# Rest of layer 1: the next group's residual, normalisation and first feed-forward product placed between floors and lines

## The chip, the cores and the metric

One Trainium2 chip, one of its cores. The metric is the device time of one execution in microseconds, the median of several runs. A profile of one execution gives, for each engine, the start and length of every instruction, and the clock that TensorE was granted.

The engines run side by side, each through its own queue in order: TensorE (PE: products and transposes; PEld: its weight loads), VectorE (DVE), ScalarE (ACT), GpSimd (POOL) and SyncE (SP), which starts the transfers. They meet at semaphores.

## The reference

The reference runs a perceiver of two layers on 16 sequences of 64 tokens of width 128. Each layer is a cross attention to a context of 1601 rows, an attention and a feed-forward step, each added to its input. The change lies in the last two steps of layer 1:

```python
xs = shift of x by one token;  xm = x * time_mix + xs * (1 - time_mix)   # x normalised
k = exp(min(xm @ Wk.T, 60));  v = xm @ Wv.T;  r = xm @ Wr.T
wkv, sum_k = decaying sums over the tokens before, of k * v and of k
x = x + (sigmoid(r) * wkv / sum_k) @ Wo.T
h = round256(layernorm(x) @ w1 + b1)
h = round256(piecewise_linear_gelu(h))          # 32 segments of 1/4 on [-4, 4]
x = x + round256(h @ w2 + b2)
```

## The kernel before, in words

The kernel runs cross attention 0, the rest of layer 0, cross attention 1 and the rest of layer 1 one after the other. Only the last, `rest_of_layer_1`, is touched. It takes the 1024 tokens in GROUPS = 4 groups of 256 (DUET = 2 tiles of 128 rows). There is no planner: each engine's block lists its steps by hand, and the order of those lists is the order of the queue.

The steps of a group n, with the line of the main instruction:

- TensorE. `turn` (L2069) transposes the normalised rows. `keys_gates_values` (L2078 to L2084) makes keys, gates and values with six 128x256 products. `project` (L2091) applies Wo. `hide` transposes the second normalisation (L2097), waits for its copy and makes the four blocks of hidden rows (L2103). `sum_up` (L2114) makes the second feed-forward product, in two halves, each after its half of val; its second tile is in the bank into which `hide` transposes.
- ScalarE. `place` (L2144) copies the transposed rows. `keys_and_gates` (L2148, L2149) makes Exp and Tanh. `present` (L2153) scales the keys of the present token into k_first. `hidden_rows` copies the transposed rows (L2158) and adds the bias to the four blocks (L2161). `curve` (L2166, L2167) makes two Gelus for half of the blocks. Two one-column activations stand where the tables for Gelu and Exp are to be loaded (L2189, L2194).
- VectorE. `products` (L2258, L2261) caps the keys and multiplies by the values. `decayed` runs the scan (L2265), then low from k_first (L2268), top, the reciprocal (L2271) and the gate. `mixed` (L2279) makes rwkv. `residual` (L2283) adds the projection and takes mean and spread. `normalise` (L2243). `floors` (L2290 to L2294) rounds half of the hidden rows and finds their segment. `lines` (L2300 to L2307) makes half of the piecewise line, val. `outputs` (L2312 to L2317) adds the second product's bias, rounds and adds the residual.
- GpSimd makes the root of each spread (L2204, L2206). SyncE stores each group's two tiles after `outputs` (L2058).

After a start that brings group 0 to its rwkv, VectorE's round for group n is residual(n), products(n+1), outputs(n-1), normalise(n), decayed(n+1), floors(n, 0), mixed(n+1), floors(n, 1), lines(n, 0), lines(n, 1). TensorE's round is hide(n), project(n+1), keys_gates_values(n+2), turn(n+3), sum_up(n). ScalarE's is present(n+1), the switch to Gelu, hidden_rows(n), curve(n, 0), curve(n, 1), the switch to Exp, keys_and_gates(n+2), place(n+3). So a group's floors wait for its own normalisation and hidden rows in the same round:

```python
dve.wait_ge(s.h_done, FF_BLOCKS * n + 2 * i + 2)     # floors(n, i)
dve.wait_ge(s.k_first, n + 1)                        # decayed(n), ahead of low
pe.wait_ge(s.val_rounded, 2 * n + i + 1)             # sum_up(n), half i
```

Of the kernel before, what the change touches and what calls it, by code (L numbers as in the profile page):

```python
# [19 lines left out]
ACT = mybir.ActivationFunctionType  # L20
# [5 lines left out]
P = 128  # L26
# [1965 lines left out]
def rest_of_layer_1(nc, g, dram, out):  # L1992
# [10 lines left out]
    with ExitStack() as ctx:  # L2003
# [6 lines left out]
        raw, mix, decay_in, first_in, w1, b1, w2, b2 = g.rest_1  # L2010
        w_mix, w_unmix, w_o = sb("w_mix", [P, 3, D]), sb("w_unmix", [P, 3, D]), sb("w_o", [P, D])
        unmix, decay, first, tiny = sb("unmix", [P, 1]), sb("decay", [P, 1]), sb("first", [P, 1]), sb("tiny", [P, 1])
        to_left, to_right, seen = sb("to_left", [P, 1]), sb("to_right", [P, 1]), sb("seen", [P, 1])
        decay_rows = sb("decay_rows", [P, 2 * SEQS, SEQ + 1])
        half = sb("half", [P, DUET])
        stats_a, spread_a, var_a, rstd_a, norm_a = (each("a" + n, shape) for n, shape in (
# [44 lines left out]
        @block.tensor  # L2061
        def _(pe):

            def turn(n):
                pe.wait_ge(s.a_norm, n + 1)
                if n > 0:
                    pe.wait_ge(s.xp_done, n)
                for t in range(DUET):
                    tr = nc.tensor.transpose(turn_ps[:, P * t:P * t + P], norm_a[n][:, t], ident)  # L2069
                tr.then_inc(s.turned, 1)  # L2070

            def keys_gates_values(n):
                pe.wait_ge(s.xp_done, n + 1)
                now, before = xp[n][:, :, 1:SEQ + 1], xp[n][:, :, 0:SEQ]
                if n > 0:
                    pe.wait_ge(s.gated, n)
                for i, w in ((0, 0), (1, 2)):
                    nc.tensor.matmul(seqs(kr_ps, i), w_mix[:, w], now, start=True, stop=False)  # L2078
                    mm = nc.tensor.matmul(seqs(kr_ps, i), w_unmix[:, w], before, start=False, stop=True)  # L2079
                mm.then_inc(s.kr_done, 1)  # L2080
                if n > 0:
                    pe.wait_ge(s.kv_done, n)
                nc.tensor.matmul(seqs(v_ps, 0), w_mix[:, 1], now, start=True, stop=False)
                nc.tensor.matmul(seqs(v_ps, 0), w_unmix[:, 1], before, start=False, stop=True).then_inc(s.v_done, 1)  # L2084

            def project(n):
                pe.wait_ge(s.rwkv_done, n + 1)
                if n > 0:
                    pe.wait_ge(s.x5_done, n)
                for t in range(DUET):  # L2090
                    mm = nc.tensor.matmul(proj_ps[:, P * t:P * t + P], flat(rwkv[n])[:, P * t:P * t + P], w_o[:], start=True, stop=True)  # L2091
                mm.then_inc(s.projected, 1)

            def hide(n):
                pe.wait_ge(s.b_norm, n + 1)
                for t in range(DUET):
                    tr = nc.tensor.transpose(turn2_ps[:, P * t:P * t + P], norm_b[n][:, t], ident)  # L2097
                tr.then_inc(s.turned2, 1)
                pe.wait_ge(s.xn_copied, n + 1)
                for m in range(FF_BLOCKS):  # L2100
                    if m % 2 == 0 and n > 0:
                        pe.wait_ge(s.h_done, FF_BLOCKS * (n - 1) + m + 2)
                    mm = nc.tensor.matmul(h_ps[m // 2][:, m % 2], w1[:, P * m:P * m + P], xn_t[n][:], start=True, stop=True)  # L2103
                    if m % 2 == 1:
                        mm.then_inc(s.hidden, 1)

            def sum_up(n):
                if n > 0:
                    pe.wait_ge(s.o_done, n)
                for i in range(2):  # L2110
                    pe.wait_ge(s.val_rounded, 2 * n + i + 1)
                    for t in range(DUET):
                        for m in (2 * i, 2 * i + 1):
                            mm = nc.tensor.matmul(out_rows[t], val[n][:, m, P * t:P * t + P], w2[:, m], start=(m == 0),  # L2114
                                                  stop=(m == FF_BLOCKS - 1))
                mm.then_inc(s.final, 1)

            for i in range(4):
                tr = nc.tensor.transpose(h_ps[0][:].rearrange("p m q -> p (m q)")[:, P * i:P * i + P], raw[:, i, :], ident)
            tr.then_inc(s.raw_turned, 1)  # L2120
            pe.wait_ge(s.edges, 2 * GROUPS)
            turn(0)
            pe.wait_ge(s.w_mixed, 3)
            keys_gates_values(0)
            turn(1)
            keys_gates_values(1)
            turn(2)
            project(0)
            for n in groups:
                hide(n)  # L2130
                if n < last:
                    project(n + 1)
                if n + 2 <= last:
                    keys_gates_values(n + 2)
                if n + 3 <= last:
                    turn(n + 3)
                sum_up(n)

        @block.scalar
        def _(act):  # L2140

            def place(n):
                act.wait_ge(s.turned, n + 1)
                nc.scalar.activation(xp[n][:, :, 1:SEQ + 1], seqs(turn_ps, 0), ACT.Copy).then_inc(s.xp_done, 1)  # L2144
# [6 lines left out]
            def present(n):  # L2151
                act.wait_ge(s.k_done, n + 1)
                nc.scalar.activation(k_first[n][:], kv[n][:, SEQS:2 * SEQS, 1:SEQ + 1], ACT.Identity, bias=tiny[:],  # L2153
                                     scale=first[:]).then_inc(s.k_first, 1)

            def hidden_rows(n):
                act.wait_ge(s.turned2, n + 1)
                nc.scalar.activation(xn_t[n][:], turn2_ps[:, 0:WIDE], ACT.Copy).then_inc(s.xn_copied, 1)  # L2158
                for m in range(FF_BLOCKS):
                    act.wait_ge(s.hidden, 2 * n + m // 2 + 1)  # L2160
                    nc.scalar.activation(h[n][:, m], h_ps[m // 2][:, m % 2], ACT.Identity, bias=b1[:, m:m + 1]).then_inc(s.h_done, 1)  # L2161
# [21 lines left out]
            present(0)  # L2183
            keys_and_gates(1)
            place(2)
            for n in groups:
                if n < last:
                    present(n + 1)
                nc.scalar.activation(seen[:], tiny[:], ACT.Gelu)  # L2189
                hidden_rows(n)  # L2190
                curve(n, 0)
                curve(n, 1)
                if n + 2 <= last:
                    nc.scalar.activation(seen[:], tiny[:], ACT.Exp)  # L2194
                    keys_and_gates(n + 2)
                if n + 3 <= last:
                    place(n + 3)

        @block.gpsimd
        def _(pool):  # L2200
# [27 lines left out]
        def _(dve):  # L2228
# [11 lines left out]
            def normalise(n, rows, spread, rstd, norm, rstd_done, norm_done):  # L2240
                dve.wait_ge(rstd_done, n + 1)
                for t in range(DUET):
                    op = ts(norm[n][:, t], rows[:, t], spread[n][:, t, 0:1], rstd[n][:, t:t + 1], ALU.subtract, ALU.mult)  # L2243
                op.then_inc(norm_done, 1)
# [10 lines left out]
            def products(n):  # L2255
                keys = kv[n][:, SEQS:2 * SEQS, 1:SEQ + 1]
                dve.wait_ge(s.k_exp, n + 1)
                ts(keys, k_raw[n][:], K_CEILING, None, ALU.min).then_inc(s.k_done, 1)  # L2258
                dve.wait_ge(s.v_done, n + 1)
                dve.wait_ge(s.k_done, n + 1)  # L2260
                tt(kv[n][:, 0:SEQS, 1:SEQ + 1], keys, seqs(v_ps, 0), ALU.mult).then_inc(s.kv_done, 1)  # L2261
# [14 lines left out]
            def mixed(n):  # L2276
                dve.wait_ge(s.inverse, n + 1)
                dve.wait_ge(s.ratio, n + 1)
                tt(rwkv[n][:], top[n][:], low[n][:], ALU.mult).then_inc(s.rwkv_done, 1)  # L2279

            def residual(n):
                dve.wait_ge(s.projected, n + 1)
                tt(flat(x5[n]), proj_ps[:, 0:WIDE], rows_in(n).rearrange("p m q -> p (m q)"), ALU.add).then_inc(s.x5_done, 1)  # L2283
                dve.wait_ge(s.x5_done, n + 1)
                spread_of(n, x5[n], stats_b, spread_b, s.b_stats, s.b_spread)
# [42 lines left out]
            dve.wait_ge(s.decay_done, 1)  # L2328
            decayed(0)
            mixed(0)  # L2330
            for n in groups:
                residual(n)
                if n < last:
                    products(n + 1)
                if n > 0:
                    outputs(n - 1)
                normalise(n, x5[n], spread_b, rstd_b, norm_b, s.b_rstd, s.b_norm)
                if n < last:
                    decayed(n + 1)
                floors(n, 0)  # L2340
                if n < last:
                    mixed(n + 1)
                floors(n, 1)
                lines(n, 0)
                lines(n, 1)
            outputs(last)


# [408 lines left out]
```

## Time and profile before

| | |
|---|---|
| median of 3 runs | 1681.71 us (1681.11 to 1683.48) |
| the profiled execution's own time | 1684.89 us |
| its span, first to last instruction | 1683.0 us |
| granted TensorE clock, mean over the span | 0.975 |
| busy over the span | PE 94%, PEld 84%, DVE 75%, ACT 57%, POOL 42% |
| the stage of the change | about 1598 to 1683 us of the span |

In a row of the timeline the first number is the start in us from the span's start, the second the time from the first start to the last end of the instructions that it merges (x2, x4), then engine, line, operation, output and inputs. A bracket at the end is the time that the engine sat idle before, and what ended it. Instructions on VectorE and ScalarE overlap a little at their ends, so the next may start before the one in front has ended. The granted clock is 1.00 at TensorE's upper level of 2.4 GHz and 0.50 at its lower level of 1.2 GHz; a mean between them is a mixture. All names of this stage begin with d_; d_turn_ps stands for both banks into which is transposed.

### The profile page before, as it was taken

The numbers are of one execution on the slowest core, as the hardware profiler recorded it, in microseconds if no ns is written. First come the engines' busy times: TensorE is split into PE (matmuls) and PEld (weight loads), VectorE is DVE, ScalarE is ACT, GpSimd is POOL, SyncE is SP. The second block draws the span as 40 slices with busy tenths as digits, with TensorE's granted clock in tenths as the row PEclk, the third lists the DMA queues.
The fourth block names the chain that finished last, engine by engine and source line by source line (L and its number), as shares of the span: only waits on it lengthen the run. The fifth ranks groups of instructions, "written<-read, shape, count | busy, mean of one in ns | idle before, by whom it ended". The sixth has DMA issues, their size and how long they took to land. (4 is left out here: it accounts for less than half of the span.)

```text
span 1683.0 us, 34753 instructions
## 1 busy us (share of the span) xinstructions
PE 1578.0 (94%) x13494; PEld 1406.1 (84%) x13494; DVE 1261.1 (75%) x2816; ACT 957.8 (57%) x1788; POOL 699.3 (42%) x962
## 2 busy tenths in 40 slices
PE   6999999999997899799999999999999999999864
PEld 4777777777776788689999999999999999999843
DVE  7677777777773788578788788777887877777587
ACT  3566666666663334366566566565666666656452
POOL 3132232222301354166646655474656564661110
PEclk9999999999998899999999999999999999999985
DMA  6543563644520012300000000010100010100000
GB/s 165 126 109 99 118 169 80 137 99 102 116 60 24 1 51 95 110 32 14 33 22 32 25 23 33 21 33 14 34 20 33 14 33 20 34 1 2 1 3 10
DMA packets 32547, 90.40 MB, mean 54 GB/s; under 512 B 8536, under 2 KB 17408, under 8 KB 32384
## 3 DMA queue, kind: packets, MB, share of 16 engines
q1 hardware_dynamic: 32384, 88.18, 19.8%
q8 instruction: 107, 1.75, 0.4%
q14 instruction: 56, 0.46, 0.1%
HBM read 39.90 MB, written 8.91 MB: 29 GB/s over the span
## 5 line engine op out<-in xcount | busy, mean ns | idle before, releaser
L385 DVE TENSOR_TENSOR c_p_lo<-c_turn_ps,c_p_hi 128x512 fp32r<-128x512 f32 x384 | 264.4, 689 | 143.1 <-ACT c_p_hi L336 136.2
L336 ACT ACTIVATE c_p_hi<-c_turn_ps 128x512 fp32r<-128x512 f32 x384 | 228.1, 594 | 242.0 <-PE c_turn_ps L248 241.0
L1055 DVE TENSOR_REDUCE a_chunk_max<-a_side_ps 128x1 f32<-128x512 f32 (+1 forms) x416 | 260.6, 665 | 89.8 <-PE a_side_ps L799 89.1
L354 ACT ACTIVATE c_prob<-c_score_ps,c_neg_max 128x836 f32<-128x836 f32 (+1 forms) x256 | 245.2, 958 | 29.8 <-DVE c_neg_max L423 26.7
L376 DVE TENSOR_REDUCE c_chunk_max<-c_score_ps 128x1 f32<-128x836 f32 (+2 forms) x384 | 256.9, 721 | 3.5 <-PE c_score_ps L278 3.5
L248 PE MATMUL c_turn_ps<-consts,c_prob 128*128 128x128 f32 (+1 forms) x1792 | 244.3, 274 | 6.7 <-DVE c_p_lo L385 6.4
L966 ACT ACTIVATE a_prob<-a_st_ps 128x1024 f32<-128x1024 f32 (+1 forms) x224 | 214.0, 958 | 59.4 <-PE a_st_ps L783 59.2
L248 PEld LDWEIGHTS c_turn_ps<-consts,c_prob 128*128 128x128 f32 (+1 forms) x1792 | 207.0, 140 | 25.1 <-DVE c_p_lo L385 12.7
L799 PE MATMUL a_side_ps<-a_stack,a_q_bd 96*128 96x512 f32 (+1 forms) x512 | 160.5, 390 | 12.0 <-DVE a_q_bd L1065 3.0
L783 PE MATMUL a_st_ps<-a_q_bd,a_stack 100*128 100x256 f32 (+1 forms) x832 | 151.7, 302 | 1.3 <-DVE a_q_bd L1065 1.2
L2529 POOL CAST c_rden_hi<-c_rden 128x4 fp32r<-128x4 f32 x32 | 6.0, 187 | 353.7 <-DVE c_rden L399 353.7
L2519 PE MATMUL c_pv_ps<-c_p_hi,first_v_lo 128*128 128x256 f32 (+1 forms) x448 | 131.7, 294 | 0.0
L2519 PE MATMUL c_pv_ps<-c_p_hi,c_v_lo 128*128 128x256 f32 (+1 forms) x448 | 130.1, 290 | 0.0
L2521 PE MATMUL c_pv_ps<-c_p_lo,first_v_hi 128*128 128x256 f32 (+1 forms) x448 | 126.5, 282 | 0.0
L2520 PE MATMUL c_pv_ps<-c_p_hi,first_v_hi 128*128 128x256 f32 (+1 forms) x448 | 126.4, 282 | 0.0
L2521 PE MATMUL c_pv_ps<-c_p_lo,c_v_hi 128*128 128x256 f32 (+1 forms) x448 | 124.8, 279 | 0.0
L2520 PE MATMUL c_pv_ps<-c_p_hi,c_v_hi 128*128 128x256 f32 (+1 forms) x448 | 124.8, 279 | 0.0
L783 PEld LDWEIGHTS a_st_ps<-a_q_bd,a_stack 100*128 100x128 f32 (+1 forms) x832 | 116.0, 188 | 9.7 <-issue 4.7
L832 PE MATMUL a_pv_ps<-a_prob,a_val 128*17 128x128 f32 (+1 forms) x3328 | 116.2, 274 | 0.7 <-ACT a_prob L966 0.6
L799 PEld LDWEIGHTS a_side_ps<-a_stack,a_q_bd 96*128 96x128 f32 x512 | 83.6, 191 | 39.1 <-DVE a_chunk_max L1055 25.0
L832 PEld LDWEIGHTS a_pv_ps<-a_prob,a_val 128*17 128x17 f32 (+1 forms) x3328 | 79.5, 97 | 41.2 <-issue 37.4
L278 PE MATMUL c_score_ps<-first_x_hi,first_q_hi 128*128 128x418 f32 (+2 forms) x256 | 99.2, 388 | 5.7 <-PEq L69 2.9
(391 smaller groups left out, 3783.1 us busy)
## 6 DMA issues: line engine op xcount, KB each, us to landing
a_stack<-a_k_hi SPq DMA_DIRECT2D x128, 200.1 KB, 4.1
a_stack<-a_k_lo SPq DMA_DIRECT2D x64, 200.1 KB, 4.2
a_ctx<-in_ctx_dram SPq DMA_DIRECT2D x16, 768.0 KB
ctx_rows<-in_ctx_dram SPq DMA_DIRECT2D x16, 768.0 KB
c_q_raw<-absorbed_queries SPq DMA_DIRECT2D x15, 512.0 KB, 3.3
absorbed_queries<-b_q_out SPq DMA_DIRECT2D x8, 512.0 KB, 3.1
absorbed_queries<-last_queries SPq DMA_DIRECT2D x8, 512.0 KB, 3.1
w<-in_L_ffn_w_dram SPq DMA_DIRECT2D x2, 512.0 KB
```

The costliest lines, as they stand in the source:

```text
L248: last = nc.tensor.transpose(turn_ps[c % 2][0:rows, P * i:P * i + P], prob[(s - 1) % 2][:, col:col + rows], ident)
L336: last = nc.scalar.activation(p_hi[u][:, 4 * c:4 * c + 4, P * j:P * j + P], turn_ps[c % 2][:].rearrange("p (t q) -> p t q", t=4), ACT.Copy)
L354: nc.scalar.activation(prob[s % 2][:, probs_of[c]], score_ps[:, cols], ACT.Exp, bias=neg_max[:, s % 2:s % 2 + 1], accum_out=sums[:, (s // ...
L376: nc.vector.reduce_max(chunk_max[:, s % 2, c:c + 1], score_ps[:, maxima_of[c]], AX_X).then_inc(chunk_max_done, 1)
L385: last = nc.vector.tensor_tensor(p_lo[u][part], turn_ps[c % 2][:].rearrange("p (t q) -> p t q", t=4), p_hi[u][part].bitcast(F32), ALU.subt ...
L783: last = nc.tensor.matmul(st_ps[t % 2][0:rows, i, 256 * v:256 * v + 256], stack[:, m, 2 * u + v, col:col + rows], q_bd[m][:, 2 * u + v].re ...
L799: return nc.tensor.matmul(out, q_bd[m][0:ONES_AT, v, 2 * (j % 2):2 * (j % 2) + 2, :].rearrange("p h q -> p (h q)"), stack[0:ONES_AT, m, v, ...
L966: nc.scalar.activation(out, scores, ACT.Exp).then_inc(exp_done, 1)
L1055: nc.vector.reduce_max(out, rows, AX_X).then_inc(side_taken, 1)
L2519: nc.tensor.matmul(out, v_lo, lay.own.p_hi[u][0:rows, i, :], start=(i == 0), stop=False)
L2520: nc.tensor.matmul(out, v_hi, lay.own.p_hi[u][0:rows, i, :], start=False, stop=False)
L2521: last = nc.tensor.matmul(out, v_hi, lay.own.p_lo[u][0:rows, i, :], start=False, stop=(i == LAT))
```

## The change

Group n+1's residual moves behind floors(n, 1), its normalisation between the two lines of group n, and its `hide` and `hidden_rows` in front of `sum_up(n)` and behind `keys_and_gates(n+2)`. products and decayed of group n+2 move to the end of the round, present(n+2) behind hidden_rows(n+1). Each table switch writes a column of its own of `seen`; the fourth switch to Gelu, which loaded no table, is gone.

```diff
--- before.py
+++ after.py
@@ -2010,7 +2010,7 @@
         raw, mix, decay_in, first_in, w1, b1, w2, b2 = g.rest_1
         w_mix, w_unmix, w_o = sb("w_mix", [P, 3, D]), sb("w_unmix", [P, 3, D]), sb("w_o", [P, D])
         unmix, decay, first, tiny = sb("unmix", [P, 1]), sb("decay", [P, 1]), sb("first", [P, 1]), sb("tiny", [P, 1])
-        to_left, to_right, seen = sb("to_left", [P, 1]), sb("to_right", [P, 1]), sb("seen", [P, 1])
+        to_left, to_right, seen = sb("to_left", [P, 1]), sb("to_right", [P, 1]), sb("seen", [P, 2 * GROUPS])
         decay_rows = sb("decay_rows", [P, 2 * SEQS, SEQ + 1])
         half = sb("half", [P, DUET])
         stats_a, spread_a, var_a, rstd_a, norm_a = (each("a" + n, shape) for n, shape in (
@@ -2126,14 +2126,16 @@
             keys_gates_values(1)
             turn(2)
             project(0)
+            hide(0)
             for n in groups:
-                hide(n)
                 if n < last:
                     project(n + 1)
                 if n + 2 <= last:
                     keys_gates_values(n + 2)
                 if n + 3 <= last:
                     turn(n + 3)
+                if n < last:
+                    hide(n + 1)
                 sum_up(n)
 
         @block.scalar
@@ -2183,18 +2185,22 @@
             present(0)
             keys_and_gates(1)
             place(2)
+            present(1)
+            nc.scalar.activation(seen[:, 0:1], tiny[:], ACT.Gelu)
+            hidden_rows(0)
             for n in groups:
-                if n < last:
-                    present(n + 1)
-                nc.scalar.activation(seen[:], tiny[:], ACT.Gelu)
-                hidden_rows(n)
                 curve(n, 0)
                 curve(n, 1)
                 if n + 2 <= last:
-                    nc.scalar.activation(seen[:], tiny[:], ACT.Exp)
+                    nc.scalar.activation(seen[:, 2 * n + 1:2 * n + 2], tiny[:], ACT.Exp)
                     keys_and_gates(n + 2)
                 if n + 3 <= last:
                     place(n + 3)
+                if n < last:
+                    hidden_rows(n + 1)
+                if n + 2 <= last:
+                    present(n + 2)
+                    nc.scalar.activation(seen[:, 2 * n + 2:2 * n + 3], tiny[:], ACT.Gelu)
 
         @block.gpsimd
         def _(pool):
@@ -2328,21 +2334,26 @@
             dve.wait_ge(s.decay_done, 1)
             decayed(0)
             mixed(0)
+            residual(0)
+            products(1)
+            normalise(0, x5[0], spread_b, rstd_b, norm_b, s.b_rstd, s.b_norm)
+            decayed(1)
             for n in groups:
-                residual(n)
-                if n < last:
-                    products(n + 1)
-                if n > 0:
-                    outputs(n - 1)
-                normalise(n, x5[n], spread_b, rstd_b, norm_b, s.b_rstd, s.b_norm)
-                if n < last:
-                    decayed(n + 1)
                 floors(n, 0)
                 if n < last:
                     mixed(n + 1)
                 floors(n, 1)
+                if n < last:
+                    residual(n + 1)
+                if n > 0:
+                    outputs(n - 1)
                 lines(n, 0)
+                if n < last:
+                    normalise(n + 1, x5[n + 1], spread_b, rstd_b, norm_b, s.b_rstd, s.b_norm)
                 lines(n, 1)
+                if n + 2 <= last:
+                    products(n + 2)
+                    decayed(n + 2)
             outputs(last)
```

## Rows read from the trace of the kernel before

**Rows 1.** Windows: stretch, us, busy of PE, PEld, DVE, ACT, POOL, then PEclk.
```profile
1630.00:1645.00 15.00, 9.50 (x42) 7.06 (x42) 14.28 (x31) 7.71 (x16) 0.22 (x1) 0.89 0.04 10
1645.00:1660.00 15.00, 7.82 (x23) 5.60 (x23) 14.16 (x28) 6.52 (x13) 0.71 (x1) 0.53 0.03 9
1660.00:1675.00 15.00, 7.39 (x22) 5.46 (x23) 9.13 (x23) 4.50 (x9) 0.93 (x2) 0.50 0.03 9
```

**Rows 2.** Timeline of VectorE, last rounds: start, us, what, idle before it.
```profile
1651.22 0.43 DVE L2290 TENSOR_SCALAR d_h<-d_h 128x512 f32<-128x512 f32 x1 [0.25 <-ACT d_h L2161]
...
1662.03 0.29 DVE L2312 TENSOR_TENSOR d_x<-d_out_ps,b 128x128 f32<-128x128 f32 x1 [1.03 <-PE d_turn_ps L2114]
...
1668.02 0.43 DVE L2290 TENSOR_SCALAR d_h<-d_h 128x512 f32<-128x512 f32 x1 [4.20 <-ACT d_h L2161]
...
1671.26 0.68 DVE L2300 TENSOR_TENSOR d_g_right<-d_g_right,d_g_left 128x512 f32<-128x512 f32 x1
...
1678.68 0.29 DVE L2312 TENSOR_TENSOR d_x<-d_out_ps,b 128x128 f32<-128x128 f32 x1 [2.17 <-PE d_turn_ps L2114]
```

**Rows 3.** The same view, groups 0 to 2: where each step starts.
```profile
1605.57 0.29 DVE L2258 TENSOR_SCALAR d_kv<-d_k_raw 128x256 f32<-128x256 f32 x1 [1.42 <-ACT d_k_raw L2148]
...
1606.51 1.24 DVE L2265 TENSOR_TENSOR_SCAN d_past<-d_decay_rows,d_kv 128x520 f32<-128x520 f32 x1
...
1622.20 0.68 DVE L2300 TENSOR_TENSOR d_g_right<-d_g_right,d_g_left 128x512 f32<-128x512 f32 x1
...
1624.79 0.68 DVE L2300 TENSOR_TENSOR d_g_right<-d_g_right,d_g_left 128x512 f32<-128x512 f32 x1
...
1627.37 0.42 DVE L2283 TENSOR_TENSOR d_x<-d_proj_ps,x_tok 128x256 f32<-128x256 f32 x1
...
1628.51 0.26 DVE L2258 TENSOR_SCALAR d_kv<-d_k_raw 128x256 f32<-128x256 f32 x1
...
1629.21 0.28 DVE L2312 TENSOR_TENSOR d_x<-d_out_ps,b 128x128 f32<-128x128 f32 x1
...
1630.40 0.60 DVE L2243 TENSOR_SCALAR d_bnorm<-d_x,d_bspread,d_brstd 128x128 f32<-128x128 f32 x2
...
1630.91 1.23 DVE L2265 TENSOR_TENSOR_SCAN d_past<-d_decay_rows,d_kv 128x520 f32<-128x520 f32 x1
...
1632.92 1.75 DVE L2271 RECIPROCAL d_low<-d_low 128x256 f32<-128x256 f32 x1
```

**Rows 4.** Timeline of TensorE: a run of mixing products, and two hides.
```profile
1606.64 0.70 PE L2078 MATMUL d_kr_ps<-d_xp,d_w_mix 128*128 128x256 f32 x2 [0.47 <-ACT d_xp L2144]
...
1608.04 0.60 PE L2079 MATMUL d_kr_ps<-d_xp,d_w_unmix 128*128 128x256 f32 x2
...
1623.96 0.38 PE L2069 MATMUL d_turn_ps<-consts,d_anorm 128*128 128x128 f32 x2
...
1631.05 0.44 PE L2097 MATMUL d_turn_ps<-consts,d_bnorm 128*128 128x128 f32 x2 [2.38 <-DVE d_bnorm L2243]
...
1631.96 3.47 PE L2103 MATMUL d_h_ps<-d_xn_t,w 128*128 128x256 f32 x8 [0.47 <-ACT d_xn_t L2158]
...
1647.08 0.69 PE L2097 MATMUL d_turn_ps<-consts,d_bnorm 128*128 128x128 f32 x2 [2.38 <-DVE d_bnorm L2243]
...
1648.24 3.78 PE L2103 MATMUL d_h_ps<-d_xn_t,w 128*128 128x256 f32 x8 [0.47 <-ACT d_xn_t L2158]
```

**Rows 5.** Timeline of ScalarE: present, switch to Gelu, last hidden rows.
```profile
1628.81 0.60 ACT L2153 ACTIVATE d_k_first<-d_kv,d_tiny,d_first 128x256 f32<-128x256 f32 x1 [3.54 <-DVE d_kv L2258]
...
1629.42 1.28 ACT L2189 ACT_TABLE_LOAD   x1
...
1635.47 0.84 ACT L2161 ACTIVATE d_h<-d_h_ps,b 128x256 f32<-128x256 f32 x2 [0.87 <-PE d_h_ps L2103]
...
1652.06 0.84 ACT L2161 ACTIVATE d_h<-d_h_ps,b 128x256 f32<-128x256 f32 x2 [0.87 <-PE d_h_ps L2103]
```

**Rows 6.** Windows of 2 us, TensorE alone: stretch, us, busy, PEclk.
```profile
1632.00:1634.00 2.00, 2.00 (x6) 0.58 0.04 11
```

## The prediction

> **What bounds the kernel now.** The change touches the last stage alone, so I read that stage first in stretches of 15 us, engine by engine [rows 1]. From 1630 to 1645 us VectorE is busy 14.28 of 15 us and TensorE 9.50; from 1660 to 1675 us VectorE falls to 9.13 and TensorE to 7.39. So VectorE's queue sets the pace while two groups overlap, and in the last 25 us neither engine does: there one chain runs from engine to engine. The granted TensorE clock is 0.89 in the mean of the first of these stretches, 0.53 and 0.50 in the two from 1645 us on. Of TensorE's two levels, 1.2 and 2.4 GHz, that means the lower one almost throughout from 1645 us.
>
> Next I read VectorE's own timeline for its idle time [rows 2]. After the second half of group 0's floors it waits four times for more than a tenth of a microsecond: 0.25 us for group 2's hidden rows, 1.03 us for the second product of group 2, 4.20 us for group 3's hidden rows, 2.17 us for the last product. Together **7.65 us**. The waits ahead of that point stay: up to floors(0, 1) the change leaves the order of every engine as it is. What VectorE computes is the same, instruction for instruction; so the change is worth the difference of these waits.
>
> **What moves.** On VectorE, residual(n+1) comes before lines(n, 0) and normalise(n+1) between the two lines, instead of after both; products and decayed for group n+2 go behind the lines; outputs(n-1) stay behind the residual. On TensorE, hide(n+1) is put ahead of sum_up(n). On ScalarE, hidden_rows(n+1), present(n+2) and the switch to Gelu follow keys_and_gates(n+2). GpSimd and the store queue keep their order.
>
> **VectorE's slots** [rows 3], start to start: residual 1.14 us (1627.37 to 1628.51), a pair of products 0.70 (1628.51 to 1629.21), outputs 1.19 (1629.21 to 1630.40), normalise 0.51 (1630.40 to 1630.91) with its result 0.60 after its start, lines 2.59 (1622.20 to 1624.79), the scan 1.23. A scan that follows its own products directly costs 0.94 from their start (1605.57 to 1606.51), 0.24 more than the slot of 0.70; this happens for groups 2 and 3. **Cost: 0.48 us.**
>
> Call T the end of normalise(n+1). Lines(n, 1) start 0.09 before T, products(n+2) at T + 2.50, and after 0.94, 1.23 and 0.04 us for a dependent start the scan's result can be used at **T + 4.71**. For group 1, residual at 1622.20, lines at 1623.34 and normalise at 1625.93 put T at 1626.53.
>
> **The new wait: k_first.** decayed(n+2) needs k_first(n+2), and present(n+2) is now queued on ScalarE behind all four rows of hidden_rows(n+1). Behind decayed's wait stands all that VectorE still has to do. With TensorE at the lower level, the last hidden row ended 5.87 us after normalise (1647.03 to 1652.90), and 5.31 us when the level fell inside the product and came back (1631.00 to 1636.31) [rows 4, 5]; from 1632 to 1634 us the clock was 0.58 in the mean [rows 6]. No hide ran at the upper level, so I build that end: 0.96 us from normalise to the product [rows 4], two of four 128x256 products that took 2.00 us at the upper level (1606.64 to 1608.64) and the other two, so 2.00, then 0.03 and 0.84 for the last two rows: 3.83. Adding present's 0.60 [rows 5], k_first comes at T + 4.43, 5.91 or 6.47; the wait is **0, 1.20 or 1.76 us for each of groups 2 and 3**.
>
> I take 0 for both. In the trace the level fell around the hides of groups 1 and 2 when TensorE had only short sum_up products behind it, with an idle time of 2.38 us before the hide [rows 4]. Now each of these two hides follows project and keys_gates_values. That is a run without a pause until 1624.34 before hide(1), at 1626.58, so 2.24 us idle; and sum_up(n) follows the hide at once. The weak spot is hide(2), where the idle time is longer: after mixed(2) stand half of both floors (some 1.6 of 3.24 [rows 2]), 1.14, 1.19, 2.59 and 0.60 us on VectorE, 7.1 us, against some 3.2 us of TensorE work (six products of 0.43 and the short ones of project), so about 3.9 us. The Trainium skill's page "TensorE: Matmul & The Clock Gate", section "What's actually happening", says that the lower level is the default, that activity releases it, and that the point of the change differs from run to run; by that rule the price above is paid in some runs, and the trace, with both 3.47 and 3.78 us for the same product, agrees.
>
> The switch to Gelu, 1.28 us and a short activation [rows 5], now starts when k_first is out. Nothing asks for Gelu until decayed, whose reciprocal alone takes 1.75 us [rows 3], and the first floors are done: **0**. If that cover went, some 1.5 us per group would show. The number of switches stays at five. keys_and_gates(n+2) and place(n+3) keep their place behind the curves, and products(2) is asked for 0.52 us later than before (1629.03 against 1628.51): 0. Each switch writes a column of its own, so no write waits for another. The stores of groups 0 to 2 leave later by a round, but group 2's outputs still stand two lines (over 5 us) ahead of the end: 0.
>
> **What is left of 4.20 us.** floors(3, 0) come in VectorE's queue at T + 2.50, for lines(2, 1) are now between them and normalise(3). The hidden rows are there 4.20 us after normalise at the lower level [rows 2] and 0.96 + 1.14 + 0.03 + 0.84 = 2.97 at the upper (1.14 is 2.00 less two products of 0.43). So **1.70 us** remains, or 0.47. I take 1.70: nothing but project(3) runs on TensorE in the 7 us before.
>
> **sum_up(2) now waits for hide(3).** outputs(2) stand 3.24 us after the start of floors(3, 0) (1668.02 to 1671.26 [rows 2]), at T + 7.44. hide(3) ends at T + 4.99 [rows 4], and both halves of sum_up(2) then run: at the lower level twice some 2.1 us (the last wait of 2.17 is one half), up to T + 9.2, a wait of 1.8; at the upper half of that, T + 7.1, no wait. I take **0**: eight products without a pause follow the hide, and in the row of 3.47 us the level rose before such a run was over. outputs(0) and outputs(1) are asked for about 8 us after their hide: 0. **The last product** keeps its 2.17 us; at the upper level it would be 1.1.
>
> **Sum.** New waits 0.48 + 0 + 0 + 1.70 + 0 + 2.17 = 4.35 against 7.65: **-3.3 us**. The profiled execution took 1684.89 us for a span of 1683.0, 3.18 over the median of 1681.71; its span would be 1679.7 and its time 1681.6. From the median: **1678.4 us**. All terms at their low ends give 0 + 0 + 0 + 0.47 + 0 + 1.1 = 1.57, so -6.1 (1675.6); all at their high ends 0.48 + 1.76 + 1.76 + 1.70 + 1.8 + 2.17 = 9.67, so +2.0 (1683.7). A measurement of this kernel can tell about 0.2% from no change, 3.4 us; the forecast lies on that line.
>
> **Rivals.**
> - *k_first takes the place of the wait removed, once or twice*: for it, the long idle time before hide(2) and that every hide so far ran mostly at the lower level; against it, the work just before. 1.20 us for one group gives 1679.6, for both 1680.8. Chance 0.25.
> - *TensorE keeps the upper level into group 3*: project(3), hide(3) and sum_up(2) are closer together. The wait for the hidden rows is between 0.47 and 1.70 and the last product between 1.1 and 2.17; halfway this is 1.2 us better, 1677.2; at the ends 1676.1. Chance 0.25.
> - *Slower*: TensorE sits at the lower level from keys_gates_values(2) on. At half the speed that run (six products of 0.43 us, the short ones of project, the transposes: an estimated 3.5 us) takes as much again, hide(1) begins 1.5 us behind normalise(1), k_first(2) comes 1.76 + 1.5 us late and k_first(3) 1.76, and outputs(2) wait 1.8: 0.48 + 3.26 + 1.76 + 1.70 + 1.8 + 2.17 = 11.2, so +3.5, 1685.2. It decides from the point where hidden_rows(1) end later than T + 4.1. In the trace the two transposes right behind that run took 0.38 us against 0.69 at the lower level [rows 4], so the run was at the upper, which speaks against it. By the Trainium skill's page "TensorE: Matmul & The Clock Gate" the lower level is the default to which a stretch of little work falls back; the trace agrees from 1645 us on, with 0.53 [rows 1]. Chance 0.05.
> - *The order changes nothing in the end*: what floors(3) gain, outputs(2) give back (1.8) with k_first twice: between 1680 and 1682. Chance 0.03.
>
> **How the numbers follow.** The forecast's case has 0.42, its own range 1677.6 to 1679.4, somewhat under half of it beyond -3.4 us. Faster: 0.18 of this case, 0.25 of the upper level, 0.01 of the rest: 0.44. Slower, the one mechanism: 0.04. Same: the remaining 0.52. The range runs from the upper-level case, 1675.9, to the k_first case with the spread of the runs before (1681.11 to 1683.48) on it, 1681.8.
>
> **What would show it.** Right: no wait above 0.2 us at decayed(2) and decayed(3), about 1.7 at floors(3, 0), none at outputs(2), 2.2 at the last outputs. Wrong: a wait of 1.2 or more for k_first (term of the hide's level), a wait at outputs(2) (sum_up behind hide), a gap before curve(1, 0) after the Gelu switch (cover), or new idle time ahead of floors(0, 1), where I expect none.

## The result, and the profile after

Over 20 runs each, the changed kernel took 1679.18 us in the median (1674.45 to 1684.92) and the kernel before 1684.78 (1679.77 to 1689.82). The ratio is **0.997, with a 95% interval of 0.996 to 0.9981**: 5.1 us less, between 3.2 and 6.7. It is faster, by somewhat more than the 3.3 us forecast, and so on the other side of the line of 0.2% on which the forecast lay. A second set of ten runs gave 0.9978 (0.9968 to 0.9988), 3.7 us.

A whole execution moves by several microseconds in stages that nobody touched. So the profiles are compared by the stage itself, from the start of group 0's rwkv to the end of VectorE's last instruction. First the kernel before, then the one after, VectorE's timeline:

```profile
1610.65 0.42 DVE L2279 TENSOR_TENSOR d_rwkv<-d_top,d_low 128x256 f32<-128x256 f32 x1
...
1679.53 0.43 DVE L2317 TENSOR_TENSOR d_x<-d_x 128x256 f32<-128x256 f32 x1
```

```profile
1606.67 0.43 DVE L2285 TENSOR_TENSOR d_rwkv<-d_top,d_low 128x256 f32<-128x256 f32 x1
...
1625.92 1.24 DVE L2271 TENSOR_TENSOR_SCAN d_past<-d_decay_rows,d_kv 128x520 f32<-128x520 f32 x1
1627.20 0.42 DVE L2274 TENSOR_TENSOR d_low<-d_k_first,d_past 128x256 f32<-128x256 f32 x1
...
1642.11 1.24 DVE L2271 TENSOR_TENSOR_SCAN d_past<-d_decay_rows,d_kv 128x520 f32<-128x520 f32 x1
1643.39 0.42 DVE L2274 TENSOR_TENSOR d_low<-d_k_first,d_past 128x256 f32<-128x256 f32 x1
...
1659.15 0.43 DVE L2296 TENSOR_SCALAR d_h<-d_h 128x512 f32<-128x512 f32 x1 [1.62 <-ACT d_h L2163]
...
1662.21 0.28 DVE L2318 TENSOR_TENSOR d_x<-d_out_ps,b 128x128 f32<-128x128 f32 x1
...
1670.81 0.29 DVE L2318 TENSOR_TENSOR d_x<-d_out_ps,b 128x128 f32<-128x128 f32 x1 [2.17 <-PE d_turn_ps L2114]
...
1671.67 0.43 DVE L2323 TENSOR_TENSOR d_x<-d_x 128x256 f32<-128x256 f32 x1
```

Before, the stage is 1679.96 - 1610.65 = 69.31 us, after 1672.10 - 1606.67 = **65.43 us**: 3.88 less. Of the four waits of [rows 2], the 0.25 and the 1.03 us are gone, 4.20 became 1.62, and 2.17 stayed. Low follows the scan at once for groups 2 and 3: there is no wait for k_first. Outputs(2) at 1662.21 wait for nothing.

TensorE's and ScalarE's timelines of the changed kernel answer to [rows 4] and [rows 5]:

```profile
1622.64 0.44 PE L2097 MATMUL d_turn_ps<-consts,d_bnorm 128*128 128x128 f32 x2 [2.21 <-DVE d_bnorm L2249]
1623.55 2.00 PE L2103 MATMUL d_h_ps<-d_xn_t,w 128*128 128x256 f32 x8 [0.47 <-ACT d_xn_t L2160]
...
1631.87 1.22 PE L2091 MATMUL d_proj_ps<-d_w_o,d_rwkv 128*128 128x128 f32 x4 [4.54 <-DVE d_rwkv L2285]
1632.88 1.06 PE L2078 MATMUL d_kr_ps<-d_xp,d_w_mix 128*128 128x256 f32 x2
...
1638.82 0.44 PE L2097 MATMUL d_turn_ps<-consts,d_bnorm 128*128 128x128 f32 x2 [2.09 <-DVE d_bnorm L2249]
1639.73 1.99 PE L2103 MATMUL d_h_ps<-d_xn_t,w 128*128 128x256 f32 x8 [0.47 <-ACT d_xn_t L2160]
...
1656.17 3.36 PE L2103 MATMUL d_h_ps<-d_xn_t,w 128*128 128x256 f32 x8 [0.47 <-ACT d_xn_t L2160]
1659.37 0.61 PE L2114 MATMUL d_out_ps<-w,d_val 128*128 128x128 f32 x4
```

```profile
1626.31 0.60 ACT L2155 ACTIVATE d_k_first<-d_kv,d_tiny,d_first 128x256 f32<-128x256 f32 x1
1626.92 1.28 ACT L2203 ACT_TABLE_LOAD   x1
...
1630.79 0.72 ACT L2168 ACTIVATE d_g_left<-d_left,d_to_left 128x512 f32<-128x512 f32 x1 [2.36 <-DVE d_left L2298]
```

The hides of groups 1 and 2 take 2.00 and 1.99 us where they took 3.47 and 3.78: they run at the upper level. In front of group 2's, project(2) and the mixing products begin at the lower level, behind 4.54 us of idle time: 1.22 and 1.06 us where the same rows take 0.71 and 0.60 at the upper. Group 3's hide begins at the lower level. After the switch to Gelu ScalarE sits idle for 2.36 us before anyone asks for a Gelu.

### The profile page after: what moved, and what is told of

It is laid out like the page before. It is cut to its first block and busy times, and to the rows that moved or that the text cites. A ratio compares the mean times of both kernels' runs of the same rounds, so it can differ in the third digit from the quotient of the medians.

```text
span 1675.2 us, 34752 instructions
## 1 busy us (share of the span) xinstructions
PE 1568.1 (94%) x13494; PEld 1401.0 (84%) x13494; DVE 1261.4 (75%) x2816; ACT 958.5 (57%) x1787; POOL 699.7 (42%) x962
```

## The experiments

All are versions of this stage. The stage's length is taken as above; the waits are VectorE's, behind the first two of some 0.80 and 0.45 us, which every version has. Each line has one profile. The two of the changed kernel differ by 0.73 us, since their hides of groups 0 and 3 ran at different levels (3.30 and 3.36 us against 3.78 and 3.78); a smaller difference between two lengths is not read from the lengths alone.

| version | ratio to before (95%) | stage, us | floors(3, 0) | last outputs | other waits over 0.2 us |
|---|---|---|---|---|---|
| before | 1 | 69.31 | 4.20 | 2.17 | 0.25, 1.03 |
| changed | 0.997 (0.996 to 0.9981) | 65.43 | 1.62 | 2.17 | none |
| changed, second set | 0.9978 (0.9968 to 0.9988) | 66.16 | 1.62 | 2.17 | 0.26, 0.30 |
| handover to group 3 alone | 0.9973 (0.9964 to 0.9982) | 66.29 | 1.62 | 2.17 | 0.25, 0.26, 0.28 |
| groups 1 and 2 alone | 0.9995 (0.9982 to 1.0008) | 69.27 | 4.20 | 2.17 | 1.03 |
| sum_up in front of hide | 1.0062 (1.0045 to 1.0078) | 77.81 | 6.01 | 1.84 | 0.23, k_first 3.36 and 4.71 |
| outputs late alone | 0.9993 (0.998 to 1.0005) | 69.36 | 3.01 | 2.17 | 0.26, 0.26, root 0.43, 0.44, 1.14 |
| hide's products twice | 1.003 (1.0019 to 1.0042) | 73.27 | 3.31 | 2.17 | 1.29, k_first 3.23 and 1.57 |
| present in front of hidden rows | 0.9978 (0.9963 to 0.9993) | 66.30 | 1.62 | 2.17 | 0.23, 0.27 |
| filler before hide(3) and sum_up(3) | 0.9964 (0.995 to 0.9977) | 63.51 | 0.42 | 1.25 | 0.25 |
| normalisation before both lines | 0.9962 (0.995 to 0.9974) | 63.88 | none | 2.13 | 0.21 |
| the same, with filler before sum_up(3) | **0.9951 (0.9937 to 0.9964)** | **63.08** | none | 1.25 | 0.25 |

**The changed kernel again.** No edit.

> The changed kernel itself, as the measure for the runs beside it. Theory (the wait of group 3 for its hidden rows shrinks, nothing new appears): 3 to 5 us under the kernel before; in the profile 1.6 us at floors(3, 0), 2.2 us at the last outputs, no wait at decayed(2), decayed(3) and outputs(2). Rival (k_first takes the place of the wait in some runs): a wait of 1.2 us at decayed(2) or decayed(3), and 1 to 2 us under the kernel before.

Measured: 0.9978, and the waits of the theory but for one. Outputs(2), for which none was expected, waited 0.30 us, for hide(3) was at the lower level throughout (3.78 us). No wait for k_first.

**Which handover holds the gain?** Two versions divide the change: one interleaves group 3 alone, the other groups 1 and 2 alone. In the first, VectorE's loop is that of before with these lines changed (hide and hidden_rows moved to match). Here and below, steps that stand one to a line in the code are run together on one line, and some conditions on n are left out:

```diff
-                residual(n); products(n + 1); outputs(n - 1); normalise(n, ...); decayed(n + 1)
+                if n < last: (the same line)
                 floors(n, 0); mixed(n + 1); floors(n, 1)
+                if n == last - 1: residual(last)
+                if n == last: outputs(last - 1)
                 lines(n, 0)
+                if n == last - 1: normalise(last, ...)
                 lines(n, 1)
```

> The order of before, with the interleaving for group 3 alone (residual(3) behind floors(2, 1), normalise(3) between the lines of group 2, hide(3) and hidden_rows(3) moved to match, outputs(2) behind floors(3, 1)). Theory (only the handover to group 3 held a wait; the rounds before it were full already): the whole gain of the change, within 1 us: about 1.6 us of wait at floors(3, 0), none at outputs(2), the 0.25 us at floors(2, 0) stays; 3 to 5 us under before. Rival (the gain comes from every round, by TensorE's work standing closer together and its clock): at least half of the gain is missing, 0 to 2 us under before.

> The changed kernel, with the handover to group 3 put back as it was before (residual(3), outputs(2) and normalise(3) behind both lines of group 2, hide(3) behind sum_up(2)); the interleaving stays for groups 1 and 2. Theory (the gain is that of the last handover, the rounds before it were full): the 1.03 us at outputs(2) and the 4.20 us at floors(3, 0) are back, no wait at floors(2, 0); within 1 us of the kernel before. Rival (each round has its share): 1.5 us or more under before.

Measured: 0.9973 and 0.9995. VectorE in the version with group 3 alone, and TensorE's hides of groups 1 and 2 in it:

```profile
1652.41 0.43 DVE L2295 TENSOR_SCALAR d_h<-d_h 128x512 f32<-128x512 f32 x1 [0.26 <-ACT d_h L2163]
...
1664.29 0.43 DVE L2295 TENSOR_SCALAR d_h<-d_h 128x512 f32<-128x512 f32 x1 [1.62 <-ACT d_h L2163]
...
1667.88 0.29 DVE L2317 TENSOR_TENSOR d_x<-d_out_ps,b 128x128 f32<-128x128 f32 x1 [0.28 <-PE d_turn_ps L2114]
```

```profile
1633.04 3.58 PE L2103 MATMUL d_h_ps<-d_xn_t,w 128*128 128x256 f32 x8 [0.47 <-ACT d_xn_t L2160]
...
1649.42 3.78 PE L2103 MATMUL d_h_ps<-d_xn_t,w 128*128 128x256 f32 x8 [0.47 <-ACT d_xn_t L2160]
```

VectorE with groups 1 and 2 alone:

```profile
1665.44 0.29 DVE L2320 TENSOR_TENSOR d_x<-d_out_ps,b 128x128 f32<-128x128 f32 x1 [1.03 <-PE d_turn_ps L2114]
...
1671.43 0.43 DVE L2298 TENSOR_SCALAR d_h<-d_h 128x512 f32<-128x512 f32 x1 [4.20 <-ACT d_h L2165]
```

The gain lies in the handover to the last group: alone it takes 3.02 us off the stage, the other two together 0.04, and the whole change 3.88 and 3.15. In the rounds before the last VectorE had other work while a hide ran, so that two slow hides (3.58 and 3.78 us) cost the first version no more than 0.26 us, at group 2's floors. Two fast ones (1.99 us each) gained the second nothing in all: the 0.25 us that it saves there go into the scans that now follow their own products (0.28 us, see below). The rival of a share for each round falls.

**TensorE's order.** The changed kernel with two lines of TensorE's loop exchanged:

```diff
-                if n < last: hide(n + 1)
                 sum_up(n)
+                if n < last: hide(n + 1)
```

> The changed kernel, with sum_up(n) put back in front of hide(n+1) on TensorE; nothing else differs. Theory (hide(n+1) in front of sum_up(n) is the part that makes the rest of the change possible, for hide is then held until lines(n, 1) are done, some 3.8 us later): k_first comes 3.5 to 5 us late for groups 2 and 3, floors(3, 0) wait 5 to 6.5 us; 10 to 14 us over the changed kernel and 6 to 10 over before. Rival (TensorE's order is of no weight, since its queue has idle time in every round): within 1 us of the changed kernel.

Measured: 1.0062, a stage of 77.81 us, 8.5 over before and about 12 over the changed kernel. Its waits on VectorE, then TensorE from the second half of sum_up(0) to hide(1):

```profile
1635.31 0.42 DVE L2274 TENSOR_TENSOR d_low<-d_k_first,d_past 128x256 f32<-128x256 f32 x1 [3.36 <-ACT d_k_first L2155]
...
1656.16 0.43 DVE L2274 TENSOR_TENSOR d_low<-d_k_first,d_past 128x256 f32<-128x256 f32 x1 [4.71 <-ACT d_k_first L2155]
...
1676.32 0.43 DVE L2296 TENSOR_SCALAR d_h<-d_h 128x512 f32<-128x512 f32 x1 [6.01 <-ACT d_h L2163]
```

```profile
1630.00 0.71 PE L2114 MATMUL d_out_ps<-w,d_val 128*128 128x128 f32 x4 [1.86 <-DVE d_val L2313]
...
1630.99 0.38 PE L2097 MATMUL d_turn_ps<-consts,d_bnorm 128*128 128x128 f32 x2
1631.85 1.99 PE L2103 MATMUL d_h_ps<-d_xn_t,w 128*128 128x256 f32 x8 [0.47 <-ACT d_xn_t L2160]
```

sum_up(n) waits for the end of lines(n, 1); what is queued behind it waits too, though its own input is there: normalise(1) had ended at 1627.36, 3.63 us before hide(1) began. The clock is not the cause, for this hide ran at the upper level (1.99 us), and hide(2) nearly so (2.43). The moved hide is what makes the rest of the change pay.

**One part alone: outputs(n-1) behind floors(n, 1)**, all else as before.

```diff
-                if n > 0: outputs(n - 1)
                 normalise(n, ...); decayed(n + 1); floors(n, 0); mixed(n + 1); floors(n, 1)
+                if n > 0: outputs(n - 1)
                 lines(n, 0)
```

> The order of before, with one part of the change alone: outputs(n-1) behind floors(n, 1) in place of ahead of normalise(n). Theory (the 1.03 us at outputs(2) is one term, the 4.20 us at floors(3, 0) another): normalise(3) no longer waits for sum_up(2), outputs(2) go behind floors(3, 1) without a wait, but floors(3, 0) still wait a whole hide chain of some 4.2 us: about 1 us under before. Rival (outputs in front of the normalisation were the whole obstacle): 3 us or more under before.

Measured: 0.9993 (0.998 to 1.0005), a stage of 69.36 us, no gain where 1 us was expected. The ratio cannot tell 1 us from none; the rows can. VectorE, then hide(3) on TensorE:

```profile
1631.22 0.60 DVE L2243 TENSOR_SCALAR d_bnorm<-d_x,d_bspread,d_brstd 128x128 f32<-128x128 f32 x2 [0.43 <-POOL d_brstd L2206]
...
1664.70 0.60 DVE L2243 TENSOR_SCALAR d_bnorm<-d_x,d_bspread,d_brstd 128x128 f32<-128x128 f32 x2 [1.14 <-POOL d_brstd L2206]
...
1668.31 0.43 DVE L2290 TENSOR_SCALAR d_h<-d_h 128x512 f32<-128x512 f32 x1 [3.01 <-ACT d_h L2161]
```

```profile
1666.27 1.99 PE L2103 MATMUL d_h_ps<-d_xn_t,w 128*128 128x256 f32 x8 [0.47 <-ACT d_xn_t L2158]
```

The theory overlooked that outputs covered GpSimd's root. Without them normalise waits 0.43 and 0.44 us for groups 1 and 2, which had been free, and 1.14 for group 3. That fact decides where outputs stand in the versions below. Here hide(3) came right behind sum_up(2) and ran at the upper level: floors(3, 0) then waited 3.01 us, against 2.97 worked out for it. At the lower level this wait was 4.20 us, so by these rows the version owes 1.2 us to the clock, and without them it would have been slower than before.

**The room in front of k_first.** Each product of a hide is issued twice, so TensorE does more work than is needed:

```diff
                 for m in range(FF_BLOCKS):
...
-                    mm = nc.tensor.matmul(h_ps[m // 2][:, m % 2], w1[...], xn_t[n][:], start=True, stop=True)
+                    for _ in range(2):
+                        mm = nc.tensor.matmul(h_ps[m // 2][:, m % 2], w1[...], xn_t[n][:], start=True, stop=True)
```

> The changed kernel, with each of the four products of every hide issued twice; nothing else differs. Theory (k_first is ready 0.28 us before decayed can use it, when the hide runs at the upper level, and floors(3, 0) wait for the first two hidden rows): the longer product adds 1.7 us at the upper level, so decayed(2) and decayed(3) each wait 1.2 to 1.6 us, more at the lower level; floors(3, 0) wait 1.7 us more, 3.3 in all; floors(0, 0) some 1.7 to 3.4 us more; 6 to 9 us over the changed kernel. Rival (the round has slack behind the hide): no wait at decayed, and only floors(0, 0) and floors(3, 0) longer, 3 to 5 us over the changed kernel.

Measured: 1.003, a stage of 73.27 us, 7.1 to 7.8 over the changed kernel. VectorE, then TensorE's hides of groups 1 and 2:

```profile
1638.15 0.43 DVE L2275 TENSOR_TENSOR d_low<-d_k_first,d_past 128x256 f32<-128x256 f32 x1 [3.23 <-ACT d_k_first L2156]
...
1655.86 0.43 DVE L2275 TENSOR_TENSOR d_low<-d_k_first,d_past 128x256 f32<-128x256 f32 x1 [1.57 <-ACT d_k_first L2156]
...
1673.32 0.43 DVE L2297 TENSOR_SCALAR d_h<-d_h 128x512 f32<-128x512 f32 x1 [3.31 <-ACT d_h L2164]
```

```profile
1630.38 0.44 PE L2097 MATMUL d_turn_ps<-consts,d_bnorm 128*128 128x128 f32 x2 [2.21 <-DVE d_bnorm L2250]
1631.30 5.39 PE L2104 MATMUL d_h_ps<-d_xn_t,w 128*128 128x256 f32 x16 [0.47 <-ACT d_xn_t L2161]
...
1650.68 3.72 PE L2104 MATMUL d_h_ps<-d_xn_t,w 128*128 128x256 f32 x16 [0.47 <-ACT d_xn_t L2161]
```

With hide(2) at the upper level (3.72 us, 1.73 more than 1.99) the wait is 1.57, so the room is 0.16 us, close to the 0.28 of the forecast; with hide(1) partly at the lower level it is 3.23. k_first stands on the edge: it costs nothing only as long as the hides of groups 1 and 2 run fast. And that is not certain. From project(1) to hide(1) TensorE's list is that of the changed kernel, and the idle time is the same 2.21 us; yet the granted clock fell from 1.00 to 0.50 between 1631.2 and 1631.4, as the hide began, and stayed there until 1634.6. A hide of single products would have met this fall too, since it came with the first product.

**present in front of hidden_rows on ScalarE.** The changed kernel, with two steps exchanged (the Gelu switch stays behind both):

```diff
+                if n + 2 <= last: present(n + 2)
                 if n < last: hidden_rows(n + 1)
-                if n + 2 <= last: present(n + 2)
```

> The changed kernel, with present(n+2) in front of hidden_rows(n+1) on ScalarE, so that k_first no longer waits for the hidden rows; nothing else differs. Theory (with the hide at the upper level k_first came in time, and floors(n+1, 0) have some 2 us of slack for hidden rows that come later): the stage within 0.5 us of the changed kernel, no wait at decayed(2) and decayed(3). Rival (k_first costs the changed kernel time in most runs): 1 to 2.5 us under it. Other rival (the copy of the normalised rows now waits for the products of the group behind, and with it hide): waits at floors(1, 0) and floors(2, 0), 1 us or more over it.

Measured: 0.9978, a stage of 66.30 us, 0.87 over the first profile of the changed kernel (0.5 was expected at most) and 0.14 over the second. No wait at decayed(2) and decayed(3), nor at floors(1, 0) and floors(2, 0), although hide(2) ran at the lower level there:

```profile
1643.93 0.69 PE L2097 MATMUL d_turn_ps<-consts,d_bnorm 128*128 128x128 f32 x2 [3.64 <-DVE d_bnorm L2250]
1647.62 3.78 PE L2103 MATMUL d_h_ps<-d_xn_t,w 128*128 128x256 f32 x8 [3.00 <-ACT d_xn_t L2160]
```

The other rival's mechanism is there, for hide(1) and hide(2) waited 3.25 and 3.00 us for their copies (0.47 us in the other versions), but VectorE waited for neither. In this order one slow hide(2) cost nothing; that makes it the safer of the two as far as one profile shows, and not faster.

**Is it the clock that leaves 1.6 and 2.2 us?** Fillers are 128x256 products into the bank of turn, which nobody reads by then:

```diff
+                if n == last - 1:
+                    fill(6); pe.wait_ge(s.o_done, last - 1); fill(4)
                 if n < last: hide(n + 1)
                 sum_up(n)
+                if n == last - 1: fill(8)
```

> The changed kernel, with filler products on TensorE into a free bank in its idle time of the last rounds (ten between project(3) and hide(3), eight between sum_up(2) and sum_up(3)), whose results nobody reads; nothing else differs. Theory (the wait at floors(3, 0) and the last product are long because TensorE is at its lower level): the granted clock stays near 1.0 from 1650 us on, floors(3, 0) wait 0.5 in place of 1.6 us, the last outputs 1.2 in place of 2.2; 1.5 to 2.2 us under the changed kernel. Rival (the level does not follow from the work in front): same waits, within 0.5 us, or later where the filler holds up hide(3).

Measured: 0.9964, a stage of 63.51 us. TensorE (x20 is ten products of two passes each) and VectorE:

```profile
1648.26 5.79 PE L2109 MATMUL d_turn_ps<-d_xn_t,d_w_mix 128*128 128x256 f32 x20
...
1655.20 1.99 PE L2103 MATMUL d_h_ps<-d_xn_t,w 128*128 128x256 f32 x8 [0.47 <-ACT d_xn_t L2170]
```

```profile
1657.24 0.43 DVE L2306 TENSOR_SCALAR d_h<-d_h 128x512 f32<-128x512 f32 x1 [0.42 <-ACT d_h L2173]
...
1667.99 0.29 DVE L2328 TENSOR_TENSOR d_x<-d_out_ps,b 128x128 f32<-128x128 f32 x1 [1.25 <-PE d_turn_ps L2118]
```

The granted clock was 0.50 when the filler began and 1.00 from 1651 us on. So work in front of hide(3) brings it to the upper level: 1.62 becomes 0.42, 2.17 becomes 1.25, together 2.1 us; the stage is 1.9 to 2.7 us shorter than the changed kernel's. The ratio alone would not show it: its interval (0.995 to 0.9977) overlaps those of the changed kernel.

**A better order.** normalise(n+1) goes in front of both lines for groups 2 and 3, behind outputs(n-1), which cover the root; then also with the last filler:

```diff
                 if n > 0: outputs(n - 1)
+                if 0 < n < last: normalise(n + 1, ...)
                 lines(n, 0)
-                if n < last: normalise(n + 1, ...)
+                if n == 0: normalise(n + 1, ...)
                 lines(n, 1)
```

> The changed kernel, with normalise(n+1) in front of both lines for groups 2 and 3, where outputs(n-1) cover GpSimd's root; nothing else differs. Theory (what is left at floors(3, 0) is one hide chain of 4.2 us against 2.5 us of lines): the wait of 1.6 us goes, nothing takes its place, the last outputs keep 2.2 us; 1.4 to 1.8 us under the changed kernel, 4.5 to 7 under before. Rival (the end is set by sum_up(2) behind hide(3)): the wait moves to outputs(2), within 0.5 us of the changed kernel.

> The version with normalise(n+1) in front of both lines for groups 2 and 3, with eight filler products between sum_up(2) and sum_up(3); nothing else differs. Theory: no wait at floors(3, 0), the last outputs wait 1.2 in place of 2.2 us; 0.8 to 1.2 us under the version without filler, 5.5 to 8 under before. Rival (the filler falls to the lower level itself and holds up sum_up(3)): within 0.5 us of the version without it, or slower.

Measured: 0.9962 and 0.9951, stages of 63.88 and 63.08 us. The wait at floors(3, 0) is gone in both, though hide(3) took 3.78 us in both. TensorE and VectorE in the first of them:

```profile
1658.05 3.78 PE L2103 MATMUL d_h_ps<-d_xn_t,w 128*128 128x256 f32 x8 [0.47 <-ACT d_xn_t L2160]
```

```profile
1661.56 0.43 DVE L2313 TENSOR_SCALAR d_val<-d_val 128x512 f32<-128x512 f32 x1
1661.90 0.42 DVE L2296 TENSOR_SCALAR d_h<-d_h 128x512 f32<-128x512 f32 x1
```

The longest wait that is left in the second:

```profile
1674.42 0.29 DVE L2324 TENSOR_TENSOR d_x<-d_out_ps,b 128x128 f32<-128x128 f32 x1 [1.25 <-PE d_turn_ps L2118]
```

At 0.9951 this version is 8.3 us under before (6.1 to 10.6). Against the changed kernel it was not timed side by side, and the two intervals touch (0.9964 and 0.996); its stage is 2.4 and 3.1 us shorter than the two of the changed kernel.

## Why the prediction was right

- **What bounds the stage**: right. VectorE's waits tell the stage's length: 5.48 us of them became 1.62, and the stage shrank by 3.88.
- **k_first, 0 of 0, 1.20 or 1.76**: 0 was right, the reason only in part, and luck has a share. In the changed kernel k_first ended 4.33 us after normalise(1) (1622.58 to 1626.91) against 4.43 worked out, and low followed at T + 4.62 against 4.71. The hides of groups 1 and 2 ran at the upper level in all six executions with single products and the changed kernel's orders of TensorE and ScalarE around them (both profiles of the changed kernel, groups 1 and 2 alone, filler, both versions with the early normalisation: 1.99 or 2.00 us each), and in none of three with the order of before there (3.47 to 3.78). But the version with each product twice, whose lists differ from the changed kernel's only by the doubled hides, has the same 2.21 us of idle time in front of hide(1) and lost the level there. So the price of 1.20 to 1.76 us may be due in some executions. How often was not measured. What work in front does to the level was shown for hide(3) alone, by the filler; for groups 1 and 2 it stays an association.
- **The idle time before hide(2), 3.9 us**: wrong. It was 2.09 us in the first profile and 0.64 in the second. The working put TensorE's own run at 3.2 us, its length at the upper level. Behind an idle time of 4.54 us, which the working left out, it began at the lower one and lasted 4.85 us (1631.87 to 1636.72), rose to the upper level on the way, and so stood closer to the hide. The fear for hide(2) did not come true because the idle time stayed short. Where it came near the working, 3.64 us in the version with present in front of hidden_rows, the level was lost (3.78 us).
- **floors(3, 0), 1.70**: measured 1.62. The lower bound, 0.47 at the upper level, measured 0.42 with filler.
- **outputs(2), 0**: 0 where the level rose inside hide(3) (3.36 us), 0.30 where it did not (3.78 us, second profile); the bound of 1.8 was never met.
- **The last product, 2.17**: unchanged; at the upper level 1.25, where 1.1 was given.
- **The scan behind its own products, 0.48 us**: too dear. In group 2 it took 0.84 us from the products' start (1625.08 to 1625.92), 0.14 more than the slot, 0.28 in all. The row of group 0 that gave 0.94 had both gaps longer by some hundredths.
- **The Gelu switch, 0**: right, with 2.36 us to spare in the first round.
- **The sum and the side of the line**: the most likely case was put under 0.2%, and the measured gain, 0.3%, is over it. The terms sum to -3.58 us where the forecast had -3.3; the stage came out at -3.88 and -3.15 in its two profiles. The 0.30 us between -3.58 and -3.88 are small times that the forecast did not count: floors(3, 1) no longer wait 0.10 us, and where a wait is gone the next instruction overlaps the one in front by some 0.09 us. The ratios give -5.1 (3.2 to 6.7) and -3.7 (2.0 to 5.4). The first length lies inside both intervals, the second inside its own and just outside the other (3.15 against 3.2). What makes up the rest of the larger figure was not settled; nothing outside the stage was changed.
- **The time itself**, 1679.18 us against 1678.4, is closer than the working deserves: the three runs that it started from had a median of 1681.71 us, the twenty of the result 1684.78, and a larger gain made up for most of it.
- **The ends of the range**: 1675.9 and 1681.8 do not follow from the cases that are named for them. The upper-level case was worked out to 1676.1, and 1680.8 with the spread of the runs (1.77 us from the median to the highest) gives 1682.6. Nothing in the result hangs on it.

## What to carry to other kernels

Where one engine works its queue in order over several groups, look for the waits at the last handover: in the rounds before it, other groups' work hid the same chain here, and moving it there gained nothing that could be seen (0.9995). A step that is brought forward has to come forward on every engine of its chain: with two steps of TensorE's list in the old order, the same change cost 0.6% in place of gaining 0.3%. And before a step is moved out of a gap, ask what it covers there: outputs, taken from in front of the normalisation, laid open 0.4 to 1.1 us of a root on another engine.

## What the runs showed of the hardware that was not expected

- The same eight passes of a hide took 1.99 us at TensorE's upper level and 3.78 at the lower. Which it was went with the order of the lists for groups 1 and 2, but the order did not settle it. Behind the same run of mixing products and the same 2.21 us of idle time, hide(1) kept the upper level in the changed kernel and lost it in the version with each product twice; hide(0) took 3.30 and 3.78 us in two executions of the changed kernel. Behind short sum_up products and 2.38 us of idle time the level was lost in all four hides that stood so, before the transposes or inside the hide ([rows 4] and the version with group 3 alone: 3.47 to 3.78 us).
- Useless products can shorten the path: eighteen of them in idle time on TensorE took some 2 us off the stage.
- The start of this stage moved between 1605.77 and 1614.10 us over the twelve profiles, in front of any edit. A change of 4 us is seen in the stage's own rows long before it is seen in whole runs.
